# One five-bank ring for tokens and projections, and the cast of x moved to ScalarE

**Trace summary.** How to read it: one execution, slowest core, us unless ns; L and a number is a source line. 1 busy time by engine, 2 the same in 40 slices (tenths; PEclk the granted TensorE clock), 3 DMA queues, 4 the chain that set the end, 5 groups by cost and what they waited for, 6 DMA issues and landing times.

```text
span 3652.1 us, 61940 instructions
## 1 busy us (share of the span) xinstructions
PE 3485.5 (95%) x24532; PEld 2908.7 (80%) x24532; DVE 2869.3 (79%) x6559; ACT 973.8 (27%) x1542; POOL 555.3 (15%) x795
## 2 busy tenths in 40 slices
PE   6999679999999999599999999999999999999998
PEld 6999635555555555499999999999999999999996
DVE  7888678888888886377778787788778777778876
ACT  2444316555555556111100110110110010011011
POOL 0000213333333333100000000000000000000002
PEclk9999869999999999699999999999999999999999
DMA  5666544344444440210000000000000000000000
GB/s 200 238 214 216 170 101 91 97 110 97 105 98 103 98 103 28 82 55 8 15 22 8 15 22 8 23 15 22 8 15 22 8 15 23 8 18 20 8 8 22
DMA packets 99506, 231.97 MB, mean 64 GB/s; under 512 B 13392, under 2 KB 53968, under 8 KB 99216
## 3 DMA queue, kind: packets, MB, share of 16 engines
q1 hardware_dynamic: 99216, 228.00, 21.4%
HBM read 153.59 MB, written 74.38 MB: 62 GB/s over the span
## 4 chain that ended last, share of the span: by engine, by line
PE 55%; DVE 3%; issue 1%; ACT 0%; POOL 0%; DMA 0%; POOLq 0%; DVEq 0%
PE c_q_ps L1531 12%; PE c_q_ps L1533 12%; PE c_q_ps L1532 12%; PE c_y_ps L1589 4%; PE c_y_ps L1590 4%; PE c_y_ps L1591 4%; PE c_y_ps L1566 2%; PE c_y_ps L1561 1%; DVE c_h_res L1505 1%; PE c_x_ps L1551 1%; PE c_x_ps L1552 1%; PE c_x_ps L1553 1%; PE c_x_ps L1611 1%; PE c_x_ps L1610 1%; PE c_x_ps L1600 1%
## 5 line engine op out<-in xcount | busy, mean ns | idle before, releaser
L1531 PE MATMUL c_q_ps<-c_p_hi,c_xt_hi 128*128 128x384 f32 x2560 | 888.5, 347 | 8.9 <-DVE c_qkv L1349 4.1
L1533 PE MATMUL c_q_ps<-c_p_hi,c_xt_lo 128*128 128x384 f32 x2560 | 868.8, 339 | 0.0
L1532 PE MATMUL c_q_ps<-c_p_lo,c_xt_hi 128*128 128x384 f32 x2560 | 866.2, 338 | 0.0
L713 DVE TENSOR_REDUCE b_neg_max<-b_mx_ps 128x1 f32<-128x512 f32 (+3 forms) x1536 | 684.7, 483 | 100.9 <-PE b_mx_ps L814 76.5
L680 ACT ACTIVATE b_ex<-b_st_ps 128x1024 f32<-128x1024 f32 (+1 forms) x512 | 496.6, 971 | 422.4 <-PE b_st_ps L834 413.5
L1531 PEld LDWEIGHTS c_q_ps<-c_p_hi,c_xt_hi 128*128 128x128 f32 x2560 | 485.2, 190 | 43.7 <-issue 10.6
L1532 PEld LDWEIGHTS c_q_ps<-c_p_lo,c_xt_hi 128*128 128x128 f32 x2560 | 485.6, 190 | 25.2
L1533 PEld LDWEIGHTS c_q_ps<-c_p_hi,c_xt_lo 128*128 128x128 f32 x2560 | 484.9, 189 | 0.0
L811 PE MATMUL b_mx_ps<-b_ks,b_qs 96*128 96x512 bf16 (+3 forms) x1536 | 424.0, 314 | 63.6 <-DVE b_consts_bf L706 25.1
L1352 DVE SCALAR_TENSOR_TENSOR c_qkv<-c_q_ps,c_w,c_qkv 128x384 f32<-128x384 f32 x600 | 368.5, 616 | 103.8 <-PE c_q_ps L1533 99.8
L1352 DVE SCALAR_TENSOR_TENSOR c_qkv_odd<-c_q_ps,c_w,c_qkv_odd 128x384 f32<-128x384 f32 x525 | 323.6, 616 | 92.7 <-PE c_q_ps L1533 78.8
(11 more groups left out here) (213 smaller groups left out, 5407.4 us busy)
## 6 DMA issues: line engine op xcount, KB each, us to landing
a_x_in<-x_t SPq DMA_DIRECT2D x16, 2048.0 KB, 9.5
s_pieces<-a_pieces SPq DMA_DIRECT2D x16, 1920.0 KB, 6.9
b_qs<-s_pieces SPq DMA_DIRECT2D x64, 240.0 KB
b_ks<-s_pieces SPq DMA_DIRECT2D x64, 240.0 KB
s_h<-a_h SPq DMA_DIRECT2D x16, 640.0 KB, 10.3
s_v<-a_v_out SPq DMA_DIRECT2D x16, 640.0 KB, 7.0
b_qs<-s_pieces SPq DMA_DIRECT2D x64, 160.0 KB
b_ks<-s_pieces SPq DMA_DIRECT2D x64, 160.0 KB
```

What stands on the lines that cost most here:

```text
L713: last = nc.vector.tensor_reduce(neg_max[:, g % 2, j, to:to + 1], mx_bank[:, unit % 2, col:col + k1 - k0], AX.X, ALU.max, negate=True)
L1531: nc.tensor.matmul(dst, xt_hi[:, s, c, rows], p_hi[:, c, e], start=(c == 0), stop=False)
L1532: nc.tensor.matmul(dst, xt_hi[:, s, c, rows], p_lo[:, c, e], start=False, stop=False)
L1533: last = nc.tensor.matmul(dst, xt_lo[:, s, c, rows], p_hi[:, c, e], start=False, stop=(c == NC - 1))
```

**Old kernel.**

- time, median of 3 runs: 3651.44 us (3647.88 to 3653.61)
- the profiled execution: own time, span: 3653.8 us, 3652.1 us
- granted TensorE clock, mean: 0.971
- busy share of the span: PE, DVE, ACT, POOL: 95%, 79%, 27%, 15%
- front stage, 170 to 410 us: granted clock: 1.00

**Computes.**

```python
def reference(x, txt, ...):          # x (16, 512, 256, 4), txt (16, 128, 256)
    h = jnp.einsum('bhid,oi,od->bho', x, weighted_sum, weight)
    h = jnp.concatenate([h, txt], axis=1)          # (16, 640, 256)
    h = h + attention(layernorm(h), Wq, bq, Wk, bk, Wv, bv, Wo, bo)
    h = h + expert_ffn(layernorm(h), ...)
    return h
```

**Change tried.** The two token banks and the three projection banks become one ring of five banks, used in the order in which TensorE fills them; TensorE's waits for a free bank follow from that. The cast that makes the high half of x goes from VectorE to ScalarE, where it stands behind the copy of the token tile of the same number; for batch 0 it stands ahead of everything else on ScalarE. The subtraction stays on VectorE.

```diff
-        tok_ps = ctx.enter_context(nc.psum_tensor("a_tok_ps", [P, 2, BANK], F32))
-        ring_ps = ctx.enter_context(nc.psum_tensor("a_ring_ps", [P, 3, BANK], F32))
+        ring = ctx.enter_context(nc.psum_tensor("a_ring_ps", [P, 5, BANK], F32))
+        TURNS = 4 + 8 + NT
+        def tok_ps(b, t):
+            return ring[:, (4 + TURNS * (b - 1) + t if b else t) % 5, 0:C]
+        def ring_ps(b, n):
+            return ring[:, (4 + TURNS * b + (4 if b < B - 1 else 0) + n) % 5]
...
         @block.scalar
+            def split_high(b, s, t):
+                rows = slice(t * P, (t + 1) * P)
+                if t == 0:
+                    act.wait_ge(x_loaded[s], loads(b, s))
+                nc.scalar.copy(x_hi[:, :, rows], x_in[:, s, :, rows]).then_inc(x_high, 1)
-            def h_out(b, s):
+            def h_out(b, s, more):
                 act.wait_ge(txt_loaded[s], loads(b, s))
                 for t in range(4):
                     act.wait_ge(tok_done, 4 * b + t + 1)
-                    nc.scalar.copy(h[:, s, t, :], tok_ps[:, t % 2, 0:C]).then_inc(h_copied, 1)
+                    nc.scalar.copy(h[:, s, t, :], tok_ps(b, t)).then_inc(h_copied, 1)
+                    if more:
+                        split_high(b + 1, 1 - s, t)
...
-            h_out(0, 0)
+            for t in range(NT - 1):
+                split_high(0, 0, t)
+            h_out(0, 0, True)
...
         @block.vector
-            def split_high(b, s, t):
-                rows = slice(t * P, (t + 1) * P)
-                if t == 0:
-                    dve.wait_ge(x_loaded[s], loads(b, s))
-                nc.vector.tensor_copy(x_hi[:, :, rows], x_in[:, s, :, rows]).then_inc(x_high, 1)
...
             for t in range(NT - 1):
                 stats_of(0, 0, t)
-                split_high(1, 1, t)
                 split_low(1, 1, t)
...
                     for t in range(NT - 2):
                         stats_of(b + 1, 1 - s, t)
                         if ahead >= 2:
-                            split_high(b + 2, s, t)
                             split_low(b + 2, s, t)
...
                 for n in range(QK):
                     remainder(b, s, n)
-                    if n == 0 and ahead >= 2:
-                        split_high(b + 2, s, NT - 2)
                     if n == 1 and ahead >= 2:
                         split_low(b + 2, s, NT - 2)
...
         @block.tensor
             def tokens(b, s):
                 for t in range(4):
                     pe.wait_ge(x_low, 4 * b + t + 1)
-                    if t >= 2:
-                        pe.wait_ge(h_copied, 4 * b + t - 1)
-                    elif t == 0:
-                        pe.wait_ge(h_copied, 4 * b)
+                    if b == 1 and t:
+                        pe.wait_ge(h_copied, t)
+                    elif b > 1:
+                        pe.wait_ge(v_copied, NT * (b - 2) + t + 1)
...
             def project(b):
                 pe.wait_ge(xt_low, b + 1)
-                pe.wait_ge(v_copied, NT * b)
                 for n in range(QK):
-                    if n >= 3:
-                        pe.wait_ge(qk_rest, QK * b + n - 2)
+                    if n >= 5:
+                        pe.wait_ge(qk_rest, QK * b + n - 4)
+                    elif b == B - 1:
+                        pe.wait_ge(v_copied, NT * (b - 1) + n + 1)
+                    elif n:
+                        pe.wait_ge(h_copied, 4 * (b + 1) + n)
+                    elif b:
+                        pe.wait_ge(v_copied, NT * b)
+                    else:
+                        pe.wait_ge(h_copied, 4)
...
                 for t in range(NT):
-                    if t < 3:
-                        pe.wait_ge(qk_rest, QK * b + 6 + t)
-                    else:
-                        pe.wait_ge(v_copied, NT * b + t - 2)
+                    pe.wait_ge(qk_rest, QK * b + 4 + t)
```

More of the change, by code:

```diff
@@ L181, in project @@
                     act.wait_ge(ring_qk, QK * b + n + 1)
-                    nc.scalar.activation(piece(s, n, 0), ring_ps[:, n % 3, 0:HALF], ACT.Identity,
+                    nc.scalar.activation(piece(s, n, 0), ring_ps(b, n)[:, 0:HALF], ACT.Identity,
                                          bias=bias_of(n)).then_inc(qk_high, 1)
@@ L188, in project @@
                     act.wait_ge(ring_v, NT * b + t + 1)
-                    nc.scalar.copy(v_out[:, s, t], ring_ps[:, (QK + t) % 3, 0:C]).then_inc(v_copied, 1)
+                    nc.scalar.copy(v_out[:, s, t], ring_ps(b, QK + t)[:, 0:C]).then_inc(v_copied, 1)
             def middle(b, s, n):
@@ L200, in step @@
                 if more:
-                    h_out(b + 1, 1 - s)
+                    h_out(b + 1, 1 - s, b + 2 < B)
                 project(b, s)
@@ L282, in remainder @@
                     dve.wait_ge(qk_low, QK * b + n - 3)
-                nc.vector.scalar_tensor_tensor(out=rest[:, n % 4], in0=ring_ps[:, n % 3, 0:HALF], scalar=bias_of(n),
+                nc.vector.scalar_tensor_tensor(out=rest[:, n % 4], in0=ring_ps(b, n)[:, 0:HALF], scalar=bias_of(n),
                                                in1=piece(s, n, 0), op0=ALU.add, op1=ALU.subtract).then_inc(qk_rest, 1)
@@ L291, in _ @@
             for t in range(NT - 1):
-                split_high(0, 0, t)
                 split_low(0, 0, t)
@@ L346, in tokens @@
                     pe.wait_ge(x_low, 4 * b + t + 1)
-                    if t >= 2:
-                        pe.wait_ge(h_copied, 4 * b + t - 1)
-                    elif t == 0:
-                        pe.wait_ge(h_copied, 4 * b)
+                    if b == 1 and t:
+                        pe.wait_ge(h_copied, t)
+                    elif b > 1:
+                        pe.wait_ge(v_copied, NT * (b - 2) + t + 1)
                     rows = slice(t * P, (t + 1) * P)
-                    out = tok_ps[:, t % 2, 0:C]
+                    out = tok_ps(b, t)
                     for k in range(KX):
@@ L374, in project @@
                     cols = slice(half * HALF, (half + 1) * HALF)
-                    if n >= 3:
-                        pe.wait_ge(qk_rest, QK * b + n - 2)
-                    out = ring_ps[:, n % 3, 0:HALF]
+                    if n >= 5:
[8 more added lines that the diff above has]
+                        pe.wait_ge(h_copied, 4)
+                    out = ring_ps(b, n)[:, 0:HALF]
                     for c in range(NC):
@@ L384, in project @@
                     rows = slice(t * P, (t + 1) * P)
-                    if t < 3:
-                        pe.wait_ge(qk_rest, QK * b + 6 + t)
-                    else:
-                        pe.wait_ge(v_copied, NT * b + t - 2)
-                    out = ring_ps[:, (QK + t) % 3, 0:C]
+                    pe.wait_ge(qk_rest, QK * b + 4 + t)
+                    out = ring_ps(b, QK + t)[:, 0:C]
                     for c in range(NC):
```

**After the run.** The edit hardly moved the run time (-0.2%).

The changed kernel takes 3642.82 us (median of 20 runs, 3636.19 to 3648.29); the kernel before, run beside it, 3649.22 us (median of 20, 3646.85 to 3655.49). The ratio is 0.998, with a 95% interval of 0.9973 to 0.9987: 4.7 to 9.9 us faster, 6.4 us between the medians. The gain is 0.18%, so it fell into the case "within 0.2%", which had been given 0.34, and not into the likelier one, "faster by over 0.2%".

What follows compares the result with a forecast made beforehand. The prediction took the front stage's batch to be bound by the loop through TensorE, ScalarE and VectorE's normalization. 6 us from fourteen batches plus about 3 us at the start gave 9 us: 3642.5 us, between 3635 and 3649.

Steps and rivals of the forecast that it cites:

- within 0.2%: Whole kernel: the changed kernel's time stays within 0.2% of the kernel before; chance 0.34.
- faster by over 0.2%: Whole kernel: the change makes it faster by more than 0.2%; chance 0.6.
- The loop, not TensorE, sets the batch: Front stage: only shortening the loop through the normalization shortens a batch; the five-bank ring counts as nothing.
- The size of the loop's cut: Front stage: the moved cast, 1.0 us on ScalarE, brings remainder 1 0.4 us earlier; 14 x 0.43 = 6 us.
- The start: Start of front stage: batch 1's four casts, 0.68 us each, leave VectorE's path before the first variance; about 3 us.
- The total: Whole kernel: loop and start together gain 9 us, giving 3642.5 us.
- The feared case: Front stage: ScalarE's cast takes 2 us, remainder 1 comes 0.6 us late; 8 us lost against 3 won, 3656 us.

**Why the prediction was right, and where it was off.**

The main cause: in the front stage a batch is as long as a loop through TensorE, ScalarE and VectorE, and the change takes 0.45 us off it by moving VectorE's cast of the last x tile to ScalarE. A batch fell from 24.97 to 24.52 us; 14 batches of 0.45 us are 6.3 us. In the two pairs of traces (each kernel was traced twice) the last batch's `a_rstd`, the factor of the normalization, came 6.9 and 7.0 us earlier, and 6.4 us were measured between the medians.

- **The loop, not TensorE, sets the batch: right.** The forecast said that transposes, token matmuls, the last token copy, variance, remainders and normalization close a loop, and that TensorE's waits for a free PSUM bank lie beside it, so that the ring of five banks is worth nothing. With the ring alone the bank waits vanished, the batch stayed at 24.97 us and the kernel took 3649.81 us against 3649.11 us. With the cast alone, on the old banks, the batch was 24.52 us and the kernel took 3640.76 us, no more than the changed kernel's 3642.82 us. The Trainium skill, in "Perfetto Trace Analysis", section "Optimization Strategy", says that a gap repeating on the engine that should be saturated can mean too little SBUF or PSUM for the next tile. Here the repeating gap in front of the projections was one of PSUM, since five banks removed it (11.4 us to none over 170 to 410 us), but the time didn't follow: the gap moved to the transposes.
- **The size of the loop's cut: right.** The forecast let the first remainder come 0.2 us later and the second 0.4 us earlier, 0.43 us a batch; measured were 0.45 us. ScalarE's cast took 1051 ns, where 1.0 us had been estimated from the other ScalarE rows; VectorE had taken 679 ns for it. The cast is slower where it stands now, but it runs beside VectorE's statistics and variance: counted from the last token copy, the first remainder began only 0.07 us later than before, and the subtraction behind the second remainder 0.45 us earlier. The Trainium skill, in "ScalarE: Activation LUTs", section "What ACT_TABLE_LOAD costs", gives 186 ns plus 0.833 ns a column for an activation with constant scale and bias, an estimate of 1039 ns here; the trace agrees within 12 ns.
- **The start: mis-sized.** The step was that VectorE's four casts of batch 1's tiles, 0.68 us each, leave the path to the first normalization and give about 3 us. The first `a_rstd` came only 1.0 us earlier (34.84 against 35.83 us; 34.81 against 36.00 us in the second pair). The casts did leave VectorE, but then VectorE was no longer the slow one. Before, it came to the last tile 2.7 us after ScalarE had begun to copy it out:

```profile
29.85 0.37 ACT L172 COPY a_h<-a_tok_ps 128x256 f32<-128x256 f32 x1 [2.35 <-PE a_tok_ps L356]
```

```profile
32.57 0.42 DVE L248 BATCH_NORM_STATS2 a_stats<-a_h 128x6 f32<-128x256 f32 x1
```

  The changed kernel's start, on ScalarE and on VectorE:

```profile
28.56 0.37 ACT L184 COPY a_h<-a_ring_ps 128x256 f32<-128x256 f32 x1 [1.40 <-PE a_ring_ps L360]
28.83 1.05 ACT L178 CAST a_x_hi<-a_x_in 128x1024 fp32r<-128x1024 f32 x1
31.28 0.37 ACT L184 COPY a_h<-a_ring_ps 128x256 f32<-128x256 f32 x1 [1.40 <-PE a_ring_ps L360]
31.55 1.05 ACT L178 CAST a_x_hi<-a_x_in 128x1024 fp32r<-128x1024 f32 x1
```

```profile
31.69 0.43 DVE L257 BATCH_NORM_STATS2 a_stats<-a_h 128x6 f32<-128x256 f32 x1 [0.55 <-ACT a_h L184]
32.63 1.23 DVE L249 TENSOR_TENSOR a_x_lo<-a_x_in,a_x_hi 128x1024 fp32r<-128x1024 f32 x1 [0.52 <-ACT a_x_hi L178]
```

  VectorE now goes at TensorE's pace, a tile every 2.72 us: it waits 0.55 us for the token copy, and then 0.52 us for the cast, which stands behind that copy. The first `a_rstd` comes 3.56 us after the last token copy in both traces of the changed kernel, and this copy itself began later than before, at 31.28 and 31.25 us against 29.85 and 30.91 us: in the first pair the changed kernel's matmuls came every 0.21 us, about half the full rate, until 23.2 us, those of the kernel before only until 20.2 us. That the change itself makes this phase longer is not shown: with the ring alone and the casts on VectorE it lasted until 23.1 us too, and with the casts on ScalarE, the old banks and a late subtraction until 21.4 us. At the second `a_rstd` 1.1 us of the lead were left in the first pair (54.73 against 55.82 us) and nothing in the second (54.59 against 54.61 us).
- **The total.** The forecast gain was 6 + 3 = 9 us, the measured one 6.4 us (4.7 to 9.9). The term of the start, 0 to 1 us in place of 3, is the miss; by the traces the batches behind the second `a_rstd` gave 5.8 and 7.0 us, near the forecast's 6 us. The forecast time was met to 0.3 us by luck: the kernel before also came out 2.2 us lower, at 3649.22 us, than in the three runs known beforehand.
- **The feared case,** a ScalarE cast of 2 us that delays the second remainder, didn't come: the cast took half of that.

That the loop still sets the batch was shown by taking another piece off it: with the last tile's subtraction behind the normalization the batch fell by 1.01 us more, to 23.51 us, and the kernel took 3629.98 us; on the two token and three projection banks of before it was 23.55 us and 3628.02 us.

**What to carry to other kernels.**

Where the busiest engine waits at two places in each round, look for the wait that closes a loop: ending the other one only lets the engine arrive earlier at this one. Cost a piece moved to another engine by when the receiver of its result is ready, not by its length: 1051 ns on ScalarE in place of 679 ns on VectorE was a gain, because it ran beside the variance. And ask behind which wait the piece now stands, and which engine is the slow one once it is gone: at the start the cast stood behind TensorE's tile, VectorE soon waited for TensorE, and 0 to 1 us was left of 3.

**What the runs showed of the hardware.**

TensorE's clock differs between executions of one kernel. Eight traces were taken: the kernel before and the changed one twice each, four variants once each. In the second trace of the kernel before (stretch, us, PE busy and count, granted clock, DMA share, GB/s):

```profile
416.00:418.00 2.00, 0.76 (x4) 0.88 1.07 371
418.00:420.00 2.00, 2.00 (x9) 0.50 0.74 287
420.00:422.00 2.00, 2.00 (x13) 0.77 0.05 19
422.00:424.00 2.00, 2.00 (x15) 1.00 0.70 284
```

Behind the idle stretch before the last batch's projections the granted clock falls to 0.50, the level of 1.2 GHz, and is at 1.00 again from 422 us on. Of the eight traces six show this (33.15 to 33.17 us from the last `a_rstd` to the attention stage) and two don't (31.62 and 31.63 us); in the first trace of each of the two kernels TensorE had idled 2.84 us just before, without the dip (the kernel before) and with it (the changed one). It costs 1.5 us. At the start of an execution the moment differs too: in the eight traces the matmuls go from one every 0.21 us to one every 0.11 us at 20.2 to 23.2 us. The Trainium skill, in "TensorE: Matmul & The Clock Gate", section "What's actually happening", says that the point at which the clock rises varies from run to run; these traces agree for the rise at the start, and show besides that the fall can stay away.

The row's clock isn't always the rate either. In the changed kernel's first trace (busy time of PE, PEld, DVE, ACT and POOL, then granted clock, DMA share, GB/s):

```profile
20.00:22.00 2.00, 2.00 (x11) 2.00 (x11) 1.97 (x6) 0.00 (x0) 0.00 (x0) 1.00 1.04 380
...
40.00:42.00 2.00, 2.00 (x11) 2.00 (x10) 0.35 (x1) 1.23 (x1) 0.00 (x0) 0.50 0.85 245
```

Eleven matmuls started in 2 us both times, once beside a granted clock of 1.00 and once beside 0.50: at the start of an execution the count of matmuls tells the rate, and the clock's record does not.
